# Later preprocessing of the second chunk, gates and weights in pieces, and expert tiles in three lists

**Profile.** The page is one execution under the profiler, slowest core; times in us unless marked ns, Lnnn a source line. Parts: engine busy times, 40 slices in busy tenths (PEclk is TensorE's granted clock), DMA queues, the critical chain, the costliest instruction groups (busy, mean ns, idle before and its releaser), DMA issues.

```text
span 551.3 us, 14833 instructions
## 1 busy us (share of the span) xinstructions
PE 462.4 (84%) x4187; PEld 350.8 (64%) x4187; DVE 396.8 (72%) x1345; ACT 300.2 (54%) x872; POOL 350.7 (64%) x493
## 2 busy tenths in 40 slices
PE   5367794999999999999989998766899989998780
PEld 3134452666666666666666655555899879998780
DVE  7848754888897887887787787585757765555567
ACT  1143352777776756767657656424655545555440
POOL 1223362777778988988988888775745674444440
PEclk9579796999999999999999999776999999999985
DMA  9200071000001001010010110012222342223726
GB/s 305 64 10 20 10 291 74 11 21 11 21 13 30 25 22 34 26 36 25 21 35 26 30 31 26 29 36 69 65 72 62 90 105 66 70 75 91 236 68 188
DMA packets 33646, 35.03 MB, mean 64 GB/s; under 512 B 6189, under 2 KB 29200, under 8 KB 33184
## 3 DMA queue, kind: packets, MB, share of 16 engines
q1 hardware_dynamic: 26080, 20.39, 12.8%
q0 software_dynamic: 4320, 8.47, 4.6%
q10 hardware_dynamic: 3168, 5.23, 3.0%
HBM read 18.72 MB, written 11.61 MB: 55 GB/s over the span
## 4 chain that ended last, share of the span: by engine, by line
PE 47%; POOL 14%; DVE 14%; DMA 12%; issue 9%; ACT 2%; SPq 1%; DVEq 1%; POOLq 0%; ACTq 0%
PE SS L1599 7%; POOL expert_in L725 5%; PE O L1457 4%; DMA expert_out<-kp,state 4%; PE O L1610 4%; PE M L1610 3%; DMA state<-expert_in 3%; PE SX L1435 3%; PE PV L1414 3%; DMA kp<-k 3%; PE M L1509 3%; PE M L1511 2%; PE SX L1410 2%; POOL gg L745 2%; PE TA L1481 2%
## 5 line engine op out<-in xcount | busy, mean ns | idle before, releaser
L616 ACT ACTIVATE Pm<-SS,smallt 128x128 f32<-128x128 f32 x284 | 81.1, 368 | 75.7 <-PE SS L1599 75.5
L789 POOL DMA_INDIRECT expert_out<-kp,state x71 | 71.6, 1008 | 66.3 <-DVE kp L1277 57.2
L1599 PE MATMUL SS<-zT_all 128*128 128x128 f32 x568 | 77.0, 280 | 0.0
L1599 PEld LDWEIGHTS SS<-zT_all 128*128 128x128 f32 x568 | 70.9, 196 | 0.0
L943 DVE TENSOR_TENSOR Pm<-SX,cst 128x1024 f32<-128x1024 f32 x32 | 39.1, 1222 | 20.7 <-PE SS L1435 20.4
L667 POOL TENSOR_TENSOR k<-ex,rk 128x256 f32<-128x256 f32 x32 | 20.5, 642 | 50.2 <-DVE rk L910 39.4
L1457 PE MATMUL O<-Pm,vs 128*17 128x128 f32 x1024 | 49.2, 285 | 0.0
L525 ACT ACTIVATE nt<-x_all,nshift,nrs 128x128 f32<-128x128 f32 x56 | 27.3, 488 | 30.8 <-POOL nshift L687 30.7
L1457 PEld LDWEIGHTS O<-Pm,vs 128*17 128x17 f32 x1024 | 19.7, 97 | 35.3 <-issue 33.4
L725 POOL DMA_INDIRECT expert_in<-work,desti x32 | 33.3, 1041 | 10.5 <-issue 6.7
L1277 DVE TENSOR_SCALAR kp<-kp,state 128x128 f32<-128x128 f32 x71 | 22.1, 311 | 24.5 <-DVE kp L1270 23.1
(11 more groups left out here) (260 smaller groups left out, 1285.7 us busy)
## 6 DMA issues: line engine op xcount, KB each, us to landing
state<-expert_in SPq DMA_DIRECT2D x71, 65.0 KB, 1.8
kp<-k SPq DMA_DIRECT2D x32, 112.0 KB
x_all<-in_x_dram SPq DMA_DIRECT2D x8, 256.0 KB, 6.5
w1T<-in_W1T_dram SPq DMA_DIRECT2D x1, 2048.0 KB, 9.1
w2T<-in_W2T_dram SPq DMA_DIRECT2D x1, 2048.0 KB, 14.8
y_all<-expert_out ACTq DMA_DIRECT2D x4, 512.0 KB, 4.0
out_dram<-x_all SPq DMA_DIRECT2D x6, 256.0 KB, 2.4
expert_out<-kp,state POOLq DMA_INDIRECT x71, 2.3
```

Of the source, the lines that this page charges most:

```text
L616: act.activation(hT[:, u % 2, k, :], S[u % 2][:, k * P:(k + 1) * P], ACT.Gelu, bias=smallt[:, bass.ds(e * 4 + k + SM_B1, 1)]).then_inc(s[" ...
L789: pool.indirect_dma_start(Y, bass.IndirectOffsetOnAxis(ap=xt[:, u, D + 1:D + 2].bitcast(I32), axis=0), ys[:, u, :], None, bounds_check=2 * ...
L1599: ins = pe.matmul(S[u % 2][:, k * P:(k + 1) * P], w1s[:, u % 4, k * P:(k + 1) * P], xT[:, u % 4, :], start=True, stop=True)
```

**Starting point.**

| | before |
|---|---|
| time, median of 3 runs | 552.99 us (549.95 to 552.99) |
| profiled execution: its time, and its span | 553.12 us, 551.3 us |
| TensorE busy | 462.4 us, 84% |
| VectorE busy | 396.8 us, 72% |
| GpSimd busy | 350.7 us, 64% |
| ScalarE busy | 300.2 us, 54% |
| chain that ended last | PE 47%, POOL 14%, DVE 14%, DMA 12%, issue 9% |

**Computes.**

```python
h = _layernorm(x) * (1 + ca) + sa               # mod = _silu(c) @ wmod, in six parts
x = x + ga * attention(h)                       # ga, gb: sign kept, at least 0.25 in size
h = _layernorm(x) * (1 + cb) + sb
x = x + gb * ffn(h)

def attention(x):                               # 16 heads of 16
    v, p = split(_ln(x) @ W_in); q = softmax(_ln(x) @ Wq + bq); k = softmax(_ln(x) @ Wk + bk)
    k = (1 - smear) * k + smear * k_prev        # k_prev: the row before
    attn = tril(einsum('bhid,bhjd->bhij', q / s, k / s) * mask)
    o = (attn / (attn.sum(-1) + 1e-5)) @ v
    return _ln(silu(p) * o @ W_out)

def ffn(x):                                     # E = 8 experts, hidden 512, top 2
    top_logits, top_idx = top_k(x @ Wg.T, 2); top_w = softmax(top_logits)
    y = gelu(x @ W1[e].T + b1[e]) @ W2[e].T + b2[e]      # for the two chosen e
    return sum(y * top_w)
```

**Modification.** The preprocessing of the second chunk moves behind the first projections, and its transposes behind the first attention step. The gates, worked out by VectorE behind the first step, are split over five steps (`gates(n)`). The two weight matrices of the experts come in 16 pieces, one behind each `shift` from step 5 on, with their bias as a seventeenth, instead of in two transfers ahead of the shift of step 4. The first list of expert tiles comes from five chunks (33 tiles), a new middle list from the sixth (8 tiles), and the last list is as before (30 tiles). The first list is worked out inside the last attention steps; the sends, the routing of the seventh chunk and the last step's gate and projection move into the loop over the tiles. Cut to its core:

```diff
@@ constants: the list of expert tiles is cut in three
 KNOWN = 6
-FT1 = -(-(2 * B * P * KNOWN - E * (P - 1)) // P)
-FT2 = FT - FT1
+LISTED = 5
+FT1 = -(-(2 * B * P * LISTED - E * (P - 1)) // P)
+FTM = -(-(2 * B * P * KNOWN - E * (P - 1)) // P) - FT1
+FT12 = FT1 + FTM
+FT2 = FT - FT12
@@ SyncE: weights in 17 pieces, and three waits ahead of the fetches
-            sp.dma_start(b2_bc[:, :], b2.rearrange("e d -> (e d)").partition_broadcast(P)).then_inc(s["wb"], 16)
-            sp.dma_start(w1T[:, :], W1T).then_inc(s["ww"], 16)
-            sp.dma_start(w2T[:, :], W2T).then_inc(s["ww"], 16)
+            def expert_weights(i):
+
+                at = slice(i % E * HID, (i % E + 1) * HID)
+                if i < 2 * E:
+                    sp.dma_start((w1T, w2T)[i // E][:, at], (W1T, W2T)[i // E][:, at]).then_inc(s["ww"], 16)
+                else:
+                    sp.dma_start(b2_bc[:, :], b2.rearrange("e d -> (e d)").partition_broadcast(P)).then_inc(s["wb"], 16)
+
             for c in range(1, NC):
                 for b in range(B):
                     shift(c, b)
+                    if 1 <= c * B + b - B <= 2 * E + 1:
+                        expert_weights(c * B + b - B - 1)
             sp.wait_ge(s["meta"], 1)
-            sp.wait_ge(s["o"], NT)
+            sp.wait_ge(s["fs"], 1)
             sp.wait_ge(s["st"], NT - B)
             for i in range(2):
-                sp.wait_ge(s[f"c_sc{i}"], 128 * KNOWN // 2)
+                sp.wait_ge(s[f"c_sc{i}"], 128 * len(range(i, LISTED, 2)))
             for t in range(FT1):
                 fetch(t)
-            sp.wait_ge(s["meta"], 3)
+            sp.wait_ge(s["meta"], 2)
+            for i in range(2):
+                sp.wait_ge(s[f"c_sc{i}"], 128 * len(range(i, KNOWN, 2)))
+            for t in range(FT1, FT12):
+                fetch(t)
+            sp.wait_ge(s["meta"], 4)
             sp.wait_ge(s["padd"], 16 * (E + 1))
             sp.wait_ge(s["c_sc2"], 128 * (NC - KNOWN))
-            for t in range(FT1, FT):
+            for t in range(FT12, FT):
                 fetch(t)
@@ ScalarE: what stood between attention and the experts goes into the loop over expert tiles
-            take_h(NC - 2)
             normalise(NT - 1)
-            act.wait_ge(s["tg"], NT)
-            act.wait_ge(s["y"], NT - 1)
-            act.copy(gT[:, :, :], TA[:, 0:2 * P]).then_inc(s["gt"], 1)
-            act.wait_ge(s["y"], NT)
-            act.copy(y_all[:, (NT - 1) % 4, :], TA[:, 256:256 + D]).then_inc(s["yc"], 1)
-            weigh(NC - 2)
-            act.activation(seen_a[:, 2:3], cst[:, 0:1], ACT.Gelu)
-            rows_of(NC - 2)
-            normalise(NT)
             for t in range(FT):
+                if t == 2:
+                    take_h(NC - 2)
+                if t == 3:
+                    rows_of(NC - 2)
+                if t == 4:
+                    last_gate()
                 if t == 5:
+                    normalise(NT)
+                if t == 7:
+                    last_output()
+                if t == 11:
                     normalise(NT + 1)
-                if t == 9:
+                if t == 16:
                     normalise(NT + 2)
...
-                if 25 <= t <= 25 + E:
-                    pad_region(t - 25)
+                if 29 <= t <= 33:
+                    for e in range(2 * t - 58, min(2 * t - 56, E + 1)):
+                        pad_region(e)
@@ GpSimd: sends of the last three chunks
                 if c == NC - 1 and b == 3 and not early:
-                    for i in range(6):
+                    for i in range(2):
                         send(KNOWN - 1, i)
             norm_power(NT - 1)
+            send(KNOWN - 1, 2)
             gate(NT - 1, 3)
-            for i in range(6, 2 * B):
-                send(KNOWN - 1, i)
-            norm_power(NT)
-            for i in range(6):
-                send(NC - 2, i)
+            send(KNOWN - 1, 3)
             for t in range(FT):
...
                 scatter(t)
+                if t < 4:
+                    send(KNOWN - 1, 4 + t)
+                if 11 <= t < 11 + 2 * B:
+                    send(NC - 2, t - 11)
+                if 27 <= t < 27 + B:
+                    send(NC - 1, 2 * t - 54)
+                    send(NC - 1, 2 * t - 53)
@@ VectorE: start, gates behind five steps instead of one, lists
             front1(0, 0)
-            modulate_chunk(1, sq)
+            first_norm(1, sq)
             front2(0, 0)
+            front1(1, 1)
+            queries(0, 0)
+            modulate_chunk(1, sq)
...
+            front3(0, 0)
+            front2(1, 1)
+            second_norm(1, sq)
...
             for c in range(NC):
                 for b in range(B):
                     step(c, b)
-                    if c == 0 and b == 0:
-                        gates()
...
+                    if n == NT - 4:
+                        first_list()
+                    if n == NT - 3:
+                        first_tiles()
...
+                    if c == 0 or b == 0 and c == 1:
+                        gates(c * B + b)
...
             for t in range(FT):
+                if t == 1:
+                    affine(NT - 1, 3)
+                if t == 2:
+                    statistics(NT)
+                if t == 4:
+                    take_logits(NC - 2)
+                    rank(NC - 2)
+                if t == 5:
+                    choose(NC - 2)
...
+                if t == 9:
+                    take_places(NC - 2)
+                if t == 10:
+                    settle(NC - 2)
...
+                if 14 <= t < 18:
+                    middle_list(t - 14)
...
-                if 21 <= t < 28:
-                    second_list(t - 21)
+                if 27 <= t < 34:
+                    second_list(t - 27)
@@ TensorE: the transposes of the second chunk, and the last step's gate and projection
             front_vp(0, 0)
-            for c in range(1, AHEAD):
-                first_transposes(c)
+            queries(0)
+            front_qk(1, 1)
...
             for c in range(NC):
                 for b in range(B):
                     step(c, b)
-            h_transposes(NC - 2)
+                    if c == 0 and b == 0:
+                        first_transposes(1)
             g_back(NT - 1)
-            logits(NC - 2)
...
-            out_proj(NT - 1)
-            places(NC - 2)
-            pe.wait_ge(s["yc"], NT)
+            pe.wait_ge(s["yc"], NT - 1)
             for t in range(FT):
+                if t == 0:
+                    h_transposes(NC - 2)
+                if t == 2:
+                    last_gate()
+                if t == 3:
+                    logits(NC - 2)
+                if t == 5:
+                    last_output()
+                if t == 8:
+                    places(NC - 2)
```

More of the change, by code:

```diff
@@ L271, in plan @@
             return wmod_sb[0:1, plan_at - width:plan_at]
-        known, full, done, jump1 = (plan(E) for _ in range(4))
+        known, full, done, jump1, full6, leftm, offsetm, jumpm, basem, before = (plan(E) for _ in range(10))
+        cumm = cst[0:1, C_MASK:C_MASK + 3 * E].rearrange("p (i e) -> p i e", e=E)
+        gem, gnm = (cst[0:1, at:at + FTM * E].rearrange("p (t e) -> p t e", e=E)
+                    for at in (C_MASK + 3 * E, C_MASK + 3 * E + FTM * E))
         cum1 = plan(3 * E).rearrange("p (i e) -> p i e", e=E)
@@ L597, in pad_region, with last_gate, last_output @@
                 act.dma_start(X[bass.ds(r, P), :], pad[:, :]).then_inc(s["padd"], 16)
-            act.wait_ge(s["tg"], NT)
-            act.wait_ge(s["y"], NT - 1)
-            act.copy(gT[:, :, :], TA[:, 0:2 * P]).then_inc(s["gt"], 1)
-            act.wait_ge(s["y"], NT)
-            act.copy(y_all[:, (NT - 1) % 4, :], TA[:, 256:256 + D]).then_inc(s["yc"], 1)
-            weigh(NC - 2)
-            act.activation(seen_a[:, 2:3], cst[:, 0:1], ACT.Gelu)
-            rows_of(NC - 2)
-            normalise(NT)
+            def last_gate():
+                act.wait_ge(s["tg"], NT)
+                act.wait_ge(s["y"], NT - 1)
+                act.copy(gT[:, :, :], PA[:, 0:2 * P]).then_inc(s["gt"], 1)
+            def last_output():
+                act.wait_ge(s["y"], NT)
+                act.copy(y_all[:, (NT - 1) % 4, :], PA[:, 256:256 + D]).then_inc(s["yc"], 1)
             def expert(t):
@@ L656, in _, with first_power @@
             pool.wait_ge(s["half_ok"], 4)
[L657 to L660, removed]
+            def first_power(c, v_ready, r_ready):
+                pool.wait_ge(s[v_ready], c + 1)
+                pool.tensor_tensor(rstd[:, c, :], ve[:, c, :], half[:, :], ALU.pow).then_inc(s[r_ready], 1)
+            first_power(0, "a_ve", "a_rs")
+            first_power(0, "a_ve2", "a_rs2")
+            first_power(1, "a_ve", "a_rs")
             def keys(n):
@@ L1003, in step @@
                     settle(c - BEHIND)
[L1005 to L1032, removed]
@@ new lines, in gate_sizes @@
+            def gate_sizes(i, tmp, size, done):
```

(223 more changed lines are left out.)

106 lines of the change are left out of this document (47 added, 59 removed).

**Forecast.** The prediction took VectorE and one DMA to hold the start, and the handover's sends, routing and fetches to delay the experts. It summed 5 + 4 + 10.5 + 15 - 3 - 4 - 1.5 = 26, so 527 us from 552.99, range 514 to 538.

**After the run.** Run time went down by 4.7%.

The changed kernel takes 526.88 us (median of 4 runs, 524.6 to 527.06) beside 551.76 us of the kernel before: a ratio of 0.9533, 95% interval 0.9478 to 0.9588, or about 25.8 us of 553. The profiled execution has a span of 525.1 us instead of 551.3 us.

A forecast was written before the change was run, and what follows sets the result against it.

The forecast's parts named there:

- the start: Opening of the kernel: gates 5, second chunk 4 and weights 10.5 us, together 19.5 us to be won.
- the lists: Handover and expert loop: 15 us won less 3, 4 and 1.5 us of costs, 6.5 us net.
- The weights, 10.5 us: At the start: expert weights in pieces no longer delay the copy fetching the previous key row, winning 10.5 us.
- The gates, 5 us of the 8.1 us in one piece: At the start: gates split over five steps partly fit VectorE's idle time, winning 5 us of 8.1 us.
- The second chunk, 4 us: At the start: its four normalisations (2.09 us) and work around them leave the path, an estimated 4 us won.
- The handover, 15 us: From attention's last gate to the first expert product, 19.5 us: a five-chunk list avoids waits, winning 15 us.
- What the handover costs elsewhere, 8.5 us: Expert loop: 3 us more TensorE work and 4 us of stretched tiles; last steps: 1.5 us for the first list.
- the part put at 1.5 us: Last attention steps: working out the first list inside them was to cost 1.5 us.
- A slower end by a loop bound by VectorE and GpSimd: Expert loop: 33 first tiles each 1 us longer, last steps lose 5, start's gains partly returned; 565 us; slower: chance 0.02.

**Why the time was predicted right, and two of its terms wrong.**

The prediction said 527 us with a range of 514 to 538 us, and 526.88 us were measured. The main cause is the start: the later second chunk, the gates in five parts and the weights in pieces, without any of the lists, took 527.57 us, a ratio of 0.9548, where the whole change has 0.9533. The total came out right by luck, because two errors cancel: the start was put at 19.5 us and measured 25.0 us, the lists were put at 6.5 us and measured 1.6 us.

- *The weights, 10.5 us: right.* In the kernel before, the fetch of the previous key row waits for 4 MB on the same queue, 12.22 us instead of 1.70. With the weights in pieces alone the kernel gained 10.6 us (6.1 to 15.2). Of the two transfers of 2048 KB the second lands after 14.8 us; the eight of 256 KB that replace it land after a median of 3.3 us. The Trainium skill says in "DMA: Bandwidth & Descriptors", section "Queues, rings and completion order", that SyncE's transfers go through its own row of rings and that each DMA engine takes the descriptors of a ring in order; the trace agrees, with those 12.22 us.

- *The gates, 5 us of the 8.1 us in one piece: right.* Split alone, they gained 6.2 us (2.8 to 9.7). In the kernel with the split gates alone one part of 1.75 us stays on the chain, ahead of the third step. In the changed kernel three parts do, of 1.75, 1.80 and 2.13 us, ahead of the third, fourth and fifth steps; the first part lies beside TensorE's work. The masked products of these steps still follow those of the step before in 8.7, 9.0 and 9.8 us, beside 8.4 and 8.7 us in the two steps behind them.

- *The second chunk, 4 us: too small; this term of the sum failed.* Moved alone, it gained 8.1 us (4.9 to 11.4). The prediction counted VectorE's work, and missed what TensorE's order hung on it: the transposes of the second chunk waited for VectorE until 30.12 us, and behind them stood 4.6 us of products for the gates and the copy of the first queries, which need nothing of that chunk. With the chunk moved, and the queries put ahead of these products, the transposes of the queries run at 22.93 us, and none of the products is on the chain; the two moves were not tried apart.

- *The handover, 15 us: a little too large.* The gate at 360.07 us, from which the prediction measured, was that of the last step but one, and part of the stretch behind it is the last step's own work. In the kernel with the lists alone the way from the last attention output to the first Gelu is 5.4 us instead of 17.8 us, so 12.4 us are won; in the changed kernel it is 5.7 us, 12.1 us.

- *What the handover costs elsewhere, 8.5 us (3 of TensorE, 4 of stretched tiles, 1.5 in the last steps): too small; this term failed as well.* With the lists alone the loop takes 9.0 us longer and the last four steps 0.4 us, so that 12.4 - 9.0 - 0.4 = 3.0 us are left in the trace, and 1.6 us (-0.7 to 3.9) in the timed runs. On top of the new start the part put at 1.5 us is the one that fails: with the lists the last four attention steps take 42.9 us instead of 36.1 us, 6.8 us more, and the loop takes 5.5 us more, so that of 18.4 - 5.7 = 12.7 us won at the handover 0.4 us are left. VectorE is busy for 33.44 us in these steps instead of 27.48 us: the first list is worked out there, and one other instruction lasts 3.00 us instead of 0.42 us. Over the old start this loss hardly shows, as the kernel before is itself slow in these steps: 39.3 us, with a granted clock of 0.60 from 351.0 to 363.6 us. All of these are single executions, and the loop's own length differs by 7 us among five kernels with the lists as before; so the small net gain is what the timed runs support, and how the cost divides between the steps and the loop stays open.

In the changed kernel the first 33 tiles take 9.3 us longer than before. The moved work is not hidden, since it meets engines that also pace the tiles. The clearest stretch is where ScalarE now starts two padding copies per tile instead of one: from the 29th tile's Gelu to the 34th's it is 17.3 us instead of 13.5 us. Its timeline in the changed kernel:

```profile
418.25 1.14 ACT L634 ACTIVATE Pm<-SS,smallt 128x128 f32<-128x128 f32 x4 [4.21 <-issue]
419.27 1.38 ACTq L617 DMA_DIRECT2D expert_in<-wmod_sb  x2
421.41 1.14 ACT L634 ACTIVATE Pm<-SS,smallt 128x128 f32<-128x128 f32 x4 [2.02 <-PE M L1732]
422.45 1.39 ACTq L617 DMA_DIRECT2D expert_in<-wmod_sb  x2
424.60 1.14 ACT L634 ACTIVATE Pm<-SS,smallt 128x128 f32<-128x128 f32 x4 [2.04 <-PE O L1732]
```

The Gelus of one tile and the next start 3.2 us apart here, and 1.9 us apart in undisturbed tiles: TensorE's 0.89 + 0.89 + 0.11 us. The chain runs through ScalarE's queue, not through its arithmetic. Further stretches of the chain go through VectorE (376 to 393 us, routing and the middle list between the copies of the tiles) and through GpSimd's sends between its scatters (394 to 402 us). How the rest of the 9.3 us divides between these two was not tried apart.

- *A slower end by a loop bound by VectorE and GpSimd, 33 us lost there:* the direction was right, the size was not; 9.3 us were lost in the first 33 tiles. The 5 us that this outcome put on the last steps did come (6.8 us beside the same start without the lists), and the start gave nothing back.

A cost that the prediction left out is TensorE's clock. In the kernel before, the projection of two matrix products takes 2.01 us right after the wait for the weights and 1.05 us a step later:

```profile
92.23 2.01 PE PV L1414 x2
...
102.22 1.05 PE PV L1414 x2
```

Ahead of the first of these TensorE had been busy for 6.39 of the 12.22 us of the wait. In the kernel before, the granted clock is 0.76 from 56 to 70 us (after the gates in one piece) and 0.63 from 84 to 98 us (after the wait):

```profile
56.00:70.00 14.00, 11.86 (x88) 7.44 (x88) 9.97 (x29) 5.94 (x16) 5.52 (x11) 0.76 0.04 11
...
84.00:98.00 14.00, 7.42 (x55) 4.58 (x56) 7.79 (x22) 5.16 (x15) 3.35 (x7) 0.63 0.10 34
```

In the same windows of the changed kernel it is 1.00:

```profile
56.00:70.00 14.00, 13.67 (x144) 9.05 (x137) 13.27 (x41) 9.73 (x28) 9.06 (x17) 1.00 0.06 18
...
84.00:98.00 14.00, 14.00 (x145) 9.68 (x144) 11.18 (x35) 9.85 (x29) 11.12 (x20) 1.00 0.18 54
```

So in both places a stall is followed by a stretch at the lower level, 1.2 instead of 2.4 GHz. The Trainium skill describes this in "TensorE: Matmul & The Clock Gate", section "Part 1: The HAM clock gate": the clock of the array is set by how busy it has been; the trace agrees, with those three pairs of rows. How much of the 25.8 us the clock gave back was not measured.

**What to carry to other kernels.**

Before sizing the delay of a piece of work, look at what stands behind it in the order of each engine that it touches, not at its own duration: the second chunk was worth 8.1 us instead of 4 us, as unrelated products and a copy stood behind its transposes and were freed by the same edit. Work that is moved out of a gap into a loop is not free when the loop's engines are near its pace: 12.4 us won at the handover became 1.6 us. And when a total comes out right, run the parts: here the second chunk was worth 4.1 us more than predicted and the lists 4.9 us less.

**What was not expected of the hardware.**

One VectorE instruction, the sum of two key tiles (128 x 256), takes 415 ns as a median in the kernel before. In the changed kernel one of its 32 instances, in the 29th step, lasts 3.00 us, and the chain has 2.29 us of issue there; with the lists alone the longest took 1.75 us, and in the kernel before 1.02 us. From the view of that line in the changed kernel (min/median/max ns, then first and last start):

```profile
L959 DVE TENSOR_TENSOR kf<-k,kp x32: 412/416/3003, 29.2 to 329.6; 128x256 f32<-128x256 f32 x32
```

Beside it, in the same kernel, GpSimd works without a gap (start us, us, engine, line, operation), of four operations here the first and the last:

```profile
304.67 0.74 POOL L779 TENSOR_TENSOR gg<-av,ps_ 128x256 f32<-128x256 f32 x1
304.74 3.00 DVE L959 TENSOR_TENSOR kf<-k,kp 128x256 f32<-128x256 f32 x1 [0.61 <-DMA kp<-k]
...
306.73 0.72 POOL L747 TENSOR_TENSOR y_all<-np,move 128x256 f32<-128x256 f32 x1
```

The sum starts 0.07 us after GpSimd's first operation and ends 0.29 us after the last. The sum of 1.75 us, with the lists alone, also ends 0.29 us after an operation of GpSimd (at 340.74 us), and that of 1.02 us, in the kernel before, 0.32 us after one. Where the sum starts first, by 0.16 us as in the third step of the changed kernel, it takes 0.42 us, and GpSimd's operation 0.84 us instead of 0.72 to 0.74 us. So GpSimd's operations very likely held the sum; no run moved them, so it is not shown. In the 29th step the sum is 2.6 us longer than its median.

The last four attention steps take 39.3 us in the kernel before, 39.7 us with the lists alone, 42.9 us in the changed kernel, and 36.1 to 37.0 us in the four kernels that have parts of the new start and the lists as before. With the new start's three parts the granted clock is 1.00 throughout them, in the kernel before 0.87 on average. So the kernel before is no good measure of what the first list costs there.
